# A relative-bias table fetched in part, its constant columns filled on chip

### What is the reference?

```python
# x: (8, 512, 128), 16 heads of 8 channels, rel_bias: (32 buckets, 16 heads)
h = layernorm(x)
q, k, v = h @ wq + bq, h @ wk + bk, h @ wv + bv
scores = q @ k.T / sqrt(8)                        # per head, 512 x 512
relative = key_position - query_position
n = -relative                                     # bucket 0 for all n <= 0,
bucket = n if n < 16 else min(31, 16 + int(log(n / 16) / log(8) * 16))
attn = softmax(scores + rel_bias[bucket])         # bucket 31 for all far n
x = x + (attn @ v) @ wo + bo
z, z_prev = layernorm(x), layernorm(x) shifted by one position
zr = mu_r * z + (1 - mu_r) * z_prev
zk = mu_k * z + (1 - mu_k) * z_prev
y = x + sigmoid(zr @ W_r.T) * (relu(zk @ W_k.T) ** 2 @ W_v.T)
```

### What was edited?

Of the 896 columns of a table, 384 on one side hold one constant of the head on every partition, 256 hold values that differ by partition, and 256 on the other side are zero on every partition. Now only the 256 in the middle come by DMA. VectorE clears the zero columns of all heads at once, before its first work. A small TensorE product puts each head's constant on all 128 partitions, ScalarE copies it out, and the 384 constant columns of both heads of a pair are filled from it by a broadcast copy: by ScalarE for pairs 0 and 1, by GpSimd for pairs 2 to 7, after the chain that ends in k_scale and before its first split of maxima. The line in DRAM is shorter, and ScalarE no longer writes its constant part.

```diff
--- before.py
+++ after.py
@@ -74,9 +74,14 @@
 NEAR_MOST = BAND - (P - CHUNK) - 1
 BAND_LINE = BAND + CHUNK
 
-LINE = 2 * LEN
 BAND_AT = NEAR_MOST - BAND_LINE + 1 + LEN - 1
 TAB = 2 * LEN - P
+
+TAB_BAND = LEN - P
+TAB_ZERO = TAB_BAND + 2 * P
+LINE = TAB_ZERO + P - 1 - BAND_AT
+LINE += LINE % 2
+ACT_FILLS = 2
 
 
 ONEHOT_COLS = BAND_LINE + 2 * EXP_ROWS
@@ -238,6 +243,7 @@
         proj_bias = sb("proj_bias", [P, DIM])
         bias_line = sb("bias_line", [HEADS, LINE], BF16)
         bias_tab = sb("bias_tab", [P, HEADS, TAB], BF16)
+        near_bias = sb("near_bias", [P, HEADS], BF16)
         band_f = sb("band_f", [HEADS, BAND_LINE])
         band_parts = sb("band_parts", [HEADS, PARTS, BAND_LINE], BF16)
         band_tab = sb("band_tab", [PARTS * CHUNK, HEADS, BAND], BF16)
@@ -306,6 +312,8 @@
         line_projected, const_projected = sem("line_projected"), sem("const_projected")
         line_ready, line_stored = sem("line_ready"), sem("line_stored")
         tab_loaded = [sem(f"tab_loaded{p}") for p in range(PAIRS)]
+        near_projected, near_copied = sem("near_projected"), sem("near_copied")
+        tab_filled, late_tab_filled, tab_zeroed = sem("tab_filled"), sem("late_tab_filled"), sem("tab_zeroed")
         band_copied, band_split, band_stored = sem("band_copied"), sem("band_split"), sem("band_stored")
         band_loaded = [sem(f"band_loaded{n}") for n in range(2)]
         const_copied, k_scale_ready, k_const_ready = (
@@ -379,6 +387,11 @@
 
             return n // TILES, n % TILES // 2, n % 2
 
+        def near_columns(p):
+
+            return (bias_tab[:, 2 * p:2 * p + 2, 0:TAB_BAND],
+                    near_bias[:, 2 * p:2 * p + 2].unsqueeze(2).broadcast_to([P, 2, TAB_BAND]))
+
         def half_blocks(half):
             return range(half * HALF_NB, (half + 1) * HALF_NB)
 
@@ -413,8 +426,9 @@
         @block.sync
         def _(sp):
             def load_tab(p):
-                sp.dma_start(bias_tab[:, 2 * p:2 * p + 2, :], bass.AP(bias_line_dram.tensor, 2 * p * LINE, [
-                    [1, P], [LINE, 2], [1, TAB]])).then_inc(tab_loaded[p], 16)
+                sp.dma_start(bias_tab[:, 2 * p:2 * p + 2, TAB_BAND:TAB_ZERO], bass.AP(
+                    bias_line_dram.tensor, 2 * p * LINE + TAB_BAND - BAND_AT,
+                    [[1, P], [LINE, 2], [1, TAB_ZERO - TAB_BAND]])).then_inc(tab_loaded[p], 16)
 
             def load_band(first, end):
                 for part in range(PARTS):
@@ -644,6 +658,8 @@
             pe.wait_ge(rb_loaded, 32)
             pe.matmul(ps_exp[0][0:HEADS, 0, 0:BAND_LINE], rb_sb[:, :], onehot_sb[:, 0:BAND_LINE],
                       start=True, stop=True).then_inc(line_projected, 1)
+            pe.matmul(ps_exp[0][:, 1, 0:HEADS], onehot_sb[:, BAND_LINE - 1:BAND_LINE].broadcast_to([BUCKETS, P]),
+                      rb_sb[:, :], start=True, stop=True).then_inc(near_projected, 1)
             keep_warm(ps_max[0][:, :], WARM_NORM)
 
 
@@ -816,10 +832,14 @@
             act.wait_ge(line_projected, 1)
             line_ps = ps_exp[0][0:HEADS, 0, 0:BAND_LINE]
             backwards = bass.AP(ps_exp[0], BAND_LINE - 1, [[2 * LEN, HEADS], [-1, BAND_LINE]])
-            nc.scalar.activation(bias_line[:, BAND_AT:BAND_AT + BAND_LINE], backwards, ACT.Copy)
-            nc.scalar.activation(bias_line[:, 0:BAND_AT], ps_exp[0][0:HEADS, 0, BAND_LINE - 1:BAND_LINE]
-                                 .to_broadcast([HEADS, BAND_AT]), ACT.Copy).then_inc(line_ready, 1)
+            nc.scalar.activation(bias_line[:, 0:BAND_LINE], backwards, ACT.Copy).then_inc(line_ready, 1)
+            act.wait_ge(near_projected, 1)
+            nc.scalar.activation(near_bias[:, :], ps_exp[0][:, 1, 0:HEADS], ACT.Copy).then_inc(near_copied, 1)
             nc.scalar.activation(band_f[:, :], line_ps, ACT.Copy).then_inc(band_copied, 1)
+            act.wait_ge(near_copied, 1)
+            for p in range(ACT_FILLS):
+                tab, near = near_columns(p)
+                nc.scalar.activation(tab, near, ACT.Copy).then_inc(tab_filled, 1)
 
             for half in range(HALVES):
                 act.wait_ge(xn_transposed, half + 1)
@@ -985,6 +1005,12 @@
                 p, qb, a = max_tile(n)
                 if n % TILES == 0:
                     dve.wait_ge(tab_loaded[p], 16)
+                    if p < ACT_FILLS:
+                        dve.wait_ge(tab_filled, p + 1)
+                    else:
+                        dve.wait_ge(late_tab_filled, p - ACT_FILLS + 1)
+                    if p == 0:
+                        dve.wait_ge(tab_zeroed, 1)
                     if p >= 2:
 
                         dve.wait_ge(shift_split, p - 1)
@@ -1017,6 +1043,7 @@
             steps = (transpose_sums, invert_sums, spread_inverse)
 
             nc.vector.memset(warm[:, :].bitcast(F32), 0.0).then_inc(warm_ready, 1)
+            nc.vector.memset(bias_tab[:, :, TAB_ZERO:TAB].bitcast(F32), 0.0).then_inc(tab_zeroed, 1)
             norm(lambda half: None, lambda half: dve.wait_ge(x_loaded[half], 16), x_in, xn, xn_ready)
 
 
@@ -1131,7 +1158,7 @@
                 ins.then_inc(setup_pool, 1)
                 pool.wait_ge(setup_pool, chain[0])
 
-            nc.gpsimd.memset(bias_line[:, BAND_AT + BAND_LINE:LINE], 0.0).then_inc(line_ready, 1)
+            nc.gpsimd.memset(bias_line[:, BAND_LINE:LINE], 0.0).then_inc(line_ready, 1)
             nc.gpsimd.memset(q_stack[0:MAX_ROWS, FIRST_HEADS:, :].bitcast(F32), 0.0).then_inc(q_zeroed, 1)
             nc.gpsimd.memset(z_t[:, 0:1], 0.0)
             link(nc.gpsimd.memset(ones_row[:, :], 1.0))
@@ -1172,6 +1199,11 @@
             link(nc.gpsimd.tensor_copy(k_const_part[c, :], k_const[c, :]))
             nc.gpsimd.tensor_scalar(k_scale[c, :], k_const_part[c, :], fc_sb[c, FC_MASK + 2:FC_MASK + 3], None,
                                     ALU.add).then_inc(k_scale_ready, 1)
+
+            pool.wait_ge(near_copied, 1)
+            for p in range(ACT_FILLS, PAIRS):
+                tab, near = near_columns(p)
+                nc.gpsimd.tensor_copy(tab, near).then_inc(late_tab_filled, 1)
 
             pool.wait_ge(k_scale_ready, 1)
```

### What did one profiled run look like?

The page is one execution under the profiler, slowest core; times in us unless marked ns, Lnnn a source line. Parts: engine busy times, 40 slices in busy tenths (PEclk is TensorE's granted clock), DMA queues, the critical chain, the costliest instruction groups (busy, mean ns, idle before and its releaser), DMA issues.

```text
span 98.2 us, 3003 instructions; the slowest of 8 cores (94.3 to 98.2 us)
## 1 busy us (share of the span) xinstructions
PE 85.9 (87%) x1233; PEld 50.0 (51%) x1233; DVE 71.3 (73%) x234; ACT 55.1 (56%) x81; POOL 23.4 (24%) x53
## 2 busy tenths in 40 slices
PE   6982999998995099999999899999899999999950
PEld 2221644444532037546764467645477687954840
DVE  0399398994790388798999999999954802898570
ACT  1341563575489144765989749898587952001730
POOL 7998764008411000100001221010510040000000
PEclk9999999999999655999999999999999999999998
DMA  1934389997357889704426053000000000000003
GB/s 26 210 102 139 88 182 251 263 178 190 90 82 99 132 174 268 219 1 124 151 61 213 7 163 111 2 0 10 5 7 0 0 7 0 0 0 0 7 0 107
DMA packets 8588, 9.01 MB, mean 92 GB/s; under 512 B 2653, under 2 KB 8270, under 8 KB 8574
## 3 DMA queue, kind: packets, MB, share of 16 engines
q1 hardware_dynamic: 8238, 8.61, 37.2%
q10 hardware_dynamic: 336, 0.20, 0.7%
HBM read 7.28 MB, written 1.50 MB: 89 GB/s over the span
## 4 chain that ended last, share of the span: by engine, by line
PE 41%; DVE 29%; DMA 19%; SPq 4%; issue 2%; ACT 0%; POOL 0%; DVEq 0%
DVE ps_max L993 12%; PE ps_max L538 9%; PE ps_out L626 9%; PE ps_exp L591 9%; DMA q_image<-parts 8%; DMA bias_tab<-bias_line_dram 7%; PE ps_exp L598 3%; DMA x_in<-x 3%; PE ps_max L636 2%; PE ps_max L768 2%; PE ps_misc L626 2%; DVE xn L970 2%; DVE stats L927 2%; SPq L431 2%; PE ps_exp L636 1%
## 5 line engine op out<-in xcount | busy, mean ns | idle before, releaser
L993 DVE CUSTOM_DVE_ANT_0 ps_max<-ps_max,bias_tab 128x512 f32<-128x512 f32 x64 | 43.1, 709 | 8.9 <-DMA bias_tab<-bias_line_dram 5.6
L808 ACT ACTIVATE probs<-ps_exp 128x1024 f32<-128x1024 f32 x32 | 32.6, 1023 | 15.7 <-PE ps_exp L598 15.4
L538 PE MATMUL ps_max<-k_stack,q_stack 96*32 96x512 bf16 x256 | 29.2, 406 | 4.9 <-DVE maxes L993 4.6
L591 PE MATMUL ps_exp<-q_stack,k_stack 116*32 116x512 bf16 x256 | 28.3, 399 | 0.1
L598 PE MATMUL ps_exp<-band_tab,bc_bits 96*32 96x128 bf16 (+4 forms) x256 | 20.4, 247 | 0.0
L626 PE MATMUL ps_out<-probs,v_sb 128*32 128x256 f32 (+1 forms) x200 | 18.5, 404 | 0.0
L538 PEld LDWEIGHTS ps_max<-k_stack,q_stack 96*32 96x32 bf16 x256 | 8.0, 96 | 17.9 <-DVE maxes L993 13.2
L598 PEld LDWEIGHTS ps_exp<-band_tab,bc_bits 96*32 96x32 bf16 x256 | 10.3, 101 | 3.9 <-issue 0.6
L591 PEld LDWEIGHTS ps_exp<-q_stack,k_stack 116*32 116x32 bf16 x256 | 10.0, 98 | 3.0 <-DMA q_stack<-shift_rows 0.7
L1187 POOL CAST shift_parts<-maxes 128x8 bf16<-128x8 f32 x8 | 1.5, 189 | 40.2 <-issue 27.4
L993 DVE DVE_READ_ACCUMULATOR2_ANT maxes<- 128x1 f32 x64 | 9.0, 141 | 0.0
(11 more groups left out here) (134 smaller groups left out, 113.5 us busy)
## 6 DMA issues: line engine op xcount, KB each, us to landing
bias_tab<-bias_line_dram SPq DMA_DIRECT2D x8, 448.0 KB, 7.3
k_stack<-k_image SPq DMA_DIRECT2D x6, 96.0 KB, 2.1
q_stack<-q_image SPq DMA_DIRECT2D x12, 48.0 KB, 1.9
band_tab<-band_line_dram SPq DMA_DIRECT2D x3, 180.0 KB, 9.1
w_sb<-weights SPq DMA_DIRECT2D x1, 320.0 KB
q_stack<-qconst SPq DMA_DIRECT2D x2, 144.0 KB
k_image<-parts SPq DMA_DIRECT2D x1, 288.0 KB, 5.8
q_image<-parts SPq DMA_DIRECT2D x1, 288.0 KB, 6.7
```

The source lines that it names most:

```text
L538: mm = pe.matmul(ps_max[n % 2][c * CHUNK:(c + 1) * CHUNK, :], q_stack[0:MAX_ROWS, 2 * p + a, first:first + CHUNK], k_stack[0:MAX_ROWS, p, ...
L591: pe.matmul(ps_exp[e % 2][c * CHUNK:(c + 1) * CHUNK, a, :], k_stack[0:EXP_ROWS, p, first:first + CHUNK], q_stack[0:EXP_ROWS, 2 * p + a, :] ...
L808: nc.scalar.activation(probs[g % 2][:, p % 2, :, kb, :], ps_exp[e % 2][:, :, :], ACT.Exp).then_inc(exped, 1)
L993: nc.vector.tensor_tensor_reduce(ps_max[n % 2][:, :], ps_max[n % 2][:, :], window, 1.0, -3.0e38, ALU.add, ALU.max, maxes[p % 2][:, a, qb:q ...
```

### What were the times without the change?

| | |
|---|---|
| Time, median of 3 runs (lowest to highest) | 101.41 us (101.19 to 102.02) |
| The profiled execution: its time, its slowest core's span | 99.99 us, 98.2 us (8 cores: 94.3 to 98.2) |
| Busy: TensorE, VectorE, ScalarE, GpSimd | 85.9, 71.3, 55.1, 23.4 us |
| DMA in all; the 8 bias tables | 9.01 MB; 448.0 KB each, 7.3 us to landing (median) |
| Images of q written, seen by SyncE (chain) | 24.98 us |
| Table of pair 2: issued, landed | 26.28 us, 33.41 us |
| ScalarE: bias lines done, next work begins | 6.66 us, 9.41 us |
| First half of x landed (chain) | 4.01 us |

### Faster or slower?

Change in run time: -2.9%.

The changed kernel takes 98.28 us (median of 4 runs, 97.21 to 98.57) against 101.3 us (100.78 to 102.02) for the kernel before: a ratio of 0.971, with a 95% interval of 0.9633 to 0.9787. The ratio of every run is taken against executions of the kernel before that were made beside it.

What follows compares the result with a forecast made beforehand. The prediction took VectorE's wait for pair 2's table in the maximum pass, with TensorE starved, as the bound. Gains of 3.5 to 4 plus 0.7, less 0.3, gave about 4.2 us: 97.3 us, between 94.8 and 100.0.

Steps and rivals of the forecast that it cites:

- What bounds the stretch: Maximum pass, 15 to 41 us: VectorE idles 1.29 us for pair 1's table and 3.93 for pair 2's, and TensorE starves.
- Later pairs: Pairs after pair 2: wait for no table, bound by TensorE and VectorE, so most of the gain reaches the end.
- Traffic ahead of the images: Full queues ahead of the image loads: about 320 KB less at 240 GB/s, 1.3 us; images written near 23.5, not 25.0.
- The table of pair 2 itself: Pair 2's table, now 128 KB: lands 4.5 to 5.5 us after issue, not 7.1; gain by pair 2's start 3.5 to 4.
- The clock: TensorE in pair 2's eight tiles: with a shorter hole its clock falls less, 0.5 to 1 us more gained.
- The added work: GpSimd's six fills 5.3 us, ScalarE's two near 0.8 each, VectorE's zeroing 1 to 2: all fit in gaps.
- The other side: GpSimd fills nearer 1.6 us each move exponentials 3 us later, pair 2's table stays late: about 102.5 us; slower by over 1%: 0.06.
- crowding: Cost of crowding, place not given: 0.3 us taken off the summed gain.

### Why was the prediction right on the main mechanism and its gain too large by 1.2 us?

The forecast was 97.3 us, from a gain of 4.2; the kernel took 98.28 us, a gain of 3.0.

The main cause is shown: with less table traffic, pair 2 of the maximum pass starts earlier and pair 3 waits no longer, and from the start of pair 3 on every core takes nearly the same time. In the kernel before it starts at 32.69 us on the mean of the cores, in the changed one at 30.21; on the latest core at 33.69 and 31.23. What follows takes 63.8 and 64.0 us. Pair 3 starts at 38.9 and 36.3 us on the mean, and what follows takes 57.5 and 57.9 us; over the eight kernels measured, with pair 3 starting anywhere from 33.9 to 42.5 us, it took 57.3 to 58.5 us on every core. The measured time fell from 101.3 to 98.28 us. With the short fetches alone, the constant columns only zeroed and without the added TensorE product, the kernel took 97.36 us (ratio 0.9644); with the product and the fills but whole tables it took 101.74 us (1.0107).

- *What bounds the stretch.* The prediction named VectorE's wait for the table of pair 2, with TensorE starving behind it. Right. When only the tables of pairs 4 to 7, which nobody waits for, were fetched in part, half of the bytes were saved and the kernel took 101.26 us (ratio 1.0001).
- *Later pairs.* The prediction had them wait for no table. In the kernel before, five of eight cores waited 0.22 to 1.77 us for the table of pair 3; the slowest core, which the prediction read, waited 0.40. In the changed kernel none did. So the last table that somebody waits for is that of pair 3.
- *Traffic ahead of the images.* It was sized at 320 KB at 240 GB/s, 1.3 us, with the images written near 23.5 us in place of 25.0. This term was too large: from slowest core to slowest core they were seen written at 25.0 and then 24.1 us, and on the mean of the cores at 24.5 and 23.6, 0.9 us earlier both times. The tables of pairs 0 and 1 both go ahead of the images and each became 320 KB shorter, so twice the bytes that the forecast counted brought two thirds of its time. When only the first two tables were short they were seen written at 23.7 us, and at 25.2 when only the other six were; that first half alone gave a ratio of 0.9928, the second 0.9887.
- *The table of pair 2 itself.* It was expected to land 4.5 to 5.5 us after its issue, near 29.5, for 3.5 to 4 us gained at the start of pair 2. This is the most mis-sized term. On the slowest core of the kernel before the table landed 7.1 us after its issue. On that of the changed kernel it was issued at 25.37 and landed at 31.2, 5.84 us later, 1.3 us sooner where 1.6 to 2.6 had been expected, and VectorE still waited 2.67 us for it; on the mean of the cores it was issued at 24.9 and the pair started 5.3 us later. From slowest core to slowest core the start of pair 2 moved from 33.43 to 31.23 us, 2.2 us: 0.9 from the images and 1.3 from the table itself. The forecast took the early end of its own range, where the measured time follows the core on which the table is late. It also read the hole of 3.93 us from one core, and the others had 0 to 2.8.
- *The clock.* From a shorter hole another 0.5 to 1 us was expected. From slowest core to slowest core that is what came: the eight tiles of pair 2 took 7.27 us and then 6.32, and the rest of the span from the start of pair 2 went from 64.8 to 64.1 us. It is no general gain, though: on the mean of the cores those tiles took 6.2 and 6.1 us and the rest 63.8 and 64.0, and five of the eight cores were granted 0.83 of full clock between 30 and 40 us where before two had lost clock there (0.66 and 0.83). The hole became shorter but is still there on seven cores.
- *The added work.* GpSimd's fills were put at 0.9 us each, from the slope between two copies of the kernel before (one column 0.19 us, 128 columns 0.30, which gives 0.83 for 768), and took 4.98 us for six (0.873 each by the page), between 15.7 and 20.7 us; ScalarE's two took 1.56 us, and VectorE's clear 1.76. All sit in gaps, as forecast. Their cost of 0.3 us was set too low if anything: with whole tables they cost 1.1% (0.5 to 1.7%). On top of short tables the cost is not resolved: 0.971 with them, 0.9644 with the product left out and the constant columns only zeroed, with overlapping intervals. Where that 1.1% arises was not found; in the three kernels that had the product and fetched the first tables whole, the images were seen written at 25.2 to 25.3 us, and at 24.5 in the one before.
- *The other side.* Fills of 1.6 us each, which would have moved all exponentials, did not happen: they took 0.82 to 1.13 us.

So the slowest spans differ by 2.2 us at the start of pair 2 and 0.7 behind it, 2.9 in all, and the measured times by 3.0. The forecast had 3.5 to 4, 0.7, and 0.3 off for crowding, 4.2. The start of pair 2 is what fell short, by some 1.5 us: 0.4 to 0.6 of it because the images came earlier by 0.9 us in place of 1.3 to 1.5, and about 1 because the table of pair 2 itself landed later after its issue than forecast. The 0.3 us that the forecast took off for crowding does not show as a term of its own between the slowest spans.

A rival that the traces suggested is that the added product keeps TensorE's clock up, by shortening the gap ahead of the layer norm's end, and that this gives the gain. It is refuted: without the product, with short tables, the clock fell early on four cores and the kernel took 97.36 us; with the product and whole tables it took 101.74 us. Nor does the product always keep pair 0 early: with it and the first two tables short, pair 0 still started near 19 us on five cores.

### What carries over to other kernels?

Bytes saved on a queue are worth what they bring forward at the wait that sets the end, and here brought no gain behind it: find the last table that somebody waits for, on any core, and count the transfers up to it. Then look for the point behind which all cores take the same time (here the start of pair 3), since only what moves that point on the slowest core moves the end. Read such a wait on every core, since the slowest core's page shows the longest one and there are others close behind. Filling constants on chip cost at most some 1% here (1.1% with whole tables, not resolved with short ones), and each engine had a gap long enough for its share (VectorE about 2 us ahead of x, ScalarE 2.7 us before its first copy of the layer norm's output, GpSimd 6 us before its first split of maxima); a clear of 4.4 us ahead of x, where there is room for some 2, cost the whole gain: with the short fetches and that clear the ratio was 1.0005.

### What did the runs show of the hardware that was not expected?

TensorE's clock fell in two places, and the first hid behind the second. On four cores of the kernel before it dropped near 11 us, after a gap of 2.2 to 2.5 us ahead of the layer norm's transposes. Windows of the kernel before, core 0, then core 3:

```profile
8.00:16.00 8.00, 6.60 (x21) 3.31 (x24) 4.93 (x13) 3.60 (x10) 5.49 (x13) 0.72 0.70 209
```

```profile
8.00:16.00 8.00, 7.08 (x57) 3.54 (x58) 5.91 (x17) 4.00 (x11) 6.07 (x14) 1.00 0.78 168
```

Core 0 starts pair 0 at 19.14 us, core 3 at 16.28, and both start pair 2 at 32.4, because both wait for the same kind of late table (0.73 and 2.83 us). From pair 0 to pair 2 it takes at least 12.57 us in all traces, so by estimate a core with the early fall cannot start pair 2 before about 31.5. With short tables that can be the next limit: in the run of the short fetches alone the slowest core started pair 0 at 19.39 us, waited for no table and started pair 2 at 31.96. Why it falls on one core and not on another was not settled: a gap of 1.35 us was followed by it in the run of the short fetches alone, and one of 1.97 us in the kernel before was not.

The packets' time fell less than their bytes. With 8238 packets on the queue in each case, 31% fewer bytes (8.61 to 5.97 MB) took 33.7% of 16 engines' span in place of 37.2, that is 514 us in place of 584, 12% less; in the run of the short fetches alone 29.2% of 95.2 us, 445 us, 24% less. The Trainium skill, DMA: Bandwidth & Descriptors, "How a descriptor splits into AXI transactions", says that a descriptor which does not start on a 256-byte boundary fetches, and pays for, bytes that it does not use. The rows of these tables begin two bytes further on for each partition. In the traces of the slowest cores the median packet of 1792 bytes took 74 ns before and the median one of 512 bytes 27 ns after, 2.7 to 1 where the bytes are 3.5 to 1. That is the direction of the rule, but a fixed cost of each packet would show the same, and no run here tried aligned rows. The means were 124 and 98 ns. So much of the packets' time lies in those that took far longer than the median: of the 512-byte ones a third took over twice the median and held 81% of their time. Why was not looked into.
